# Attention stage: GpSimd's squares between two halves of the experts' weights, the root one point sooner, the layernorm chain dealt over two slots

**Profile.** How to read it: one execution, slowest core, us unless ns; L and a number is a source line. 1 busy time by engine, 2 the same in 40 slices (tenths; PEclk the granted TensorE clock), 3 DMA queues, 4 the chain that set the end, 5 groups by cost and what they waited for, 6 DMA issues and landing times. The chain is left out here.

```text
span 1618.6 us, 34136 instructions
## 1 busy us (share of the span) xinstructions
PE 1413.8 (87%) x12248; PEld 1220.7 (75%) x12248; DVE 918.5 (57%) x1994; ACT 684.9 (42%) x1260; POOL 518.9 (32%) x395
## 2 busy tenths in 40 slices
PE   6799999639989888898896699999997999999990
PEld 5688888527667666676674588888887999999990
DVE  4766675366665767657665416434434555555544
ACT  2467566313434334334342323322223555555542
POOL 0245454320333233342400000653202444444440
PEclk7699999858989799899997699999998999999995
DMA  6233421030123132231200910434208888888865
GB/s 246 82 134 130 150 72 47 27 121 14 64 69 118 38 130 78 75 116 46 74 25 20 329 52 27 153 102 146 93 23 220 235 239 235 239 234 238 233 163 214
DMA packets 101639, 204.25 MB, mean 126 GB/s; under 512 B 18496, under 2 KB 73152, under 8 KB 95296
## 3 DMA queue, kind: packets, MB, share of 16 engines
q1 hardware_dynamic: 76464, 144.92, 27.8%
q0 software_dynamic: 23088, 54.31, 11.7%
q10 hardware_dynamic: 2016, 4.08, 0.7%
HBM read 144.72 MB, written 58.55 MB: 126 GB/s over the span
## 5 line engine op out<-in xcount | busy, mean ns | idle before, releaser
L2111 PE MATMUL e_ps<-e_xhl,e_whl 128*128 128x256 f32 x1872 | 248.2, 282 | 4.8 <-DMA e_whl<-wlo 4.8
L2111 PEld LDWEIGHTS e_ps<-e_xhl,e_whl 128*128 128x128 f32 x1872 | 233.0, 189 | 5.4 <-issue 5.4
L1700 PE MATMUL d_ps<-d_xhl,d_whl 128*128 128x512 f32 x768 | 192.8, 400 | 5.6 <-DVE d_whl L1771 5.6
L1700 PEld LDWEIGHTS d_ps<-d_xhl,d_whl 128*128 128x128 f32 x768 | 143.9, 193 | 35.1 <-issue 6.0
L2008 POOL DMA_INDIRECT xs<-e_y,e_slot_id x78 | 121.8, 1562 | 83.6 <-ACT e_y L2038 68.7
L1222 ACT ACTIVATE c_qf<-c_cf,c_fc 128x512 f32<-128x512 f32 x64 | 46.1, 721 | 221.5 <-DVE c_cf L1367 221.4
L344 POOL TENSOR_TENSOR b_hhl<-b_h,b_hhl 128x512 fp32r<-128x512 f32 x64 | 94.3, 1476 | 138.2 <-ACT b_hhl L571 112.1
L2091 PE MATMUL e_ps<-e_whl,e_ghl 128*128 128x256 f32 x936 | 137.7, 282 | 0.5 <-DVE e_ghl L2186 0.5
L2174 DVE TENSOR_TENSOR e_g<-e_ps,e_act_h 128x256 f32<-128x256 f32 x156 | 66.2, 425 | 115.4 <-ACT e_act_h L2052 115.4
L2091 PEld LDWEIGHTS e_ps<-e_whl,e_ghl 128*128 128x128 f32 x936 | 120.5, 188 | 0.7 <-ACT e_ghl L2062 0.7
L1875 DVE TENSOR_TENSOR d_g<-d_ps,d_act_h 128x512 f32<-128x512 f32 x64 | 44.2, 691 | 126.1 <-PE d_ps L1700 91.9
(11 more groups left out here) (302 smaller groups left out, 2654.5 us busy)
## 6 DMA issues: line engine op xcount, KB each, us to landing
e_whl<-wlo SPq DMA_DIRECT2D x39, 1024.0 KB, 5.0
e_whl<-wlo SPq DMA_DIRECT2D x39, 512.0 KB, 3.7
c_eraw<-in_expert_w POOLq DMA_DIRECT2D x24, 512.0 KB, 4.8
wlo<-c_elo POOLq DMA_DIRECT2D x24, 512.0 KB, 3.0
wall<-in_expert_w SPq DMA_DIRECT2D x8, 1536.0 KB, 8.4
xg<-b_zeros POOLq DMA_DIRECT2D x13, 780.0 KB, 4.3
e_xr<-xg SPq DMA_DIRECT2D x39, 260.0 KB, 3.9
b_xts<-in_x_t SPq DMA_DIRECT2D x14, 512.0 KB, 5.0
```

The source lines that it names most:

```text
L1700: mm = pe.matmul(ps[:, H + 2 * (m % 2) + w, :], whl[:, wp, e, lo:lo + P], xhl[:, k, xp, kd, :], start=q == 0, stop=q == 3 * KD - 1)
L2111: mm = pe.matmul(ps[:, H + m, w * SLOT:(w + 1) * SLOT], whl[:, k, wp, lo:lo + P], xhl[:, k, xp, kd, :], start=q == 0, stop=q == 3 * KD - 1)
```

**Old kernel.**

| What | Before |
|---|---|
| Time, median of 3 runs | 1609.86 us (1609.47 to 1614.75) |
| Profiled execution, its own time | 1620.2 us |
| Its span in the trace | 1618.6 us |
| TensorE busy | 1413.8 us (87%) |
| VectorE busy | 918.5 us (57%) |
| ScalarE busy | 684.9 us (42%) |
| GpSimd busy | 518.9 us (32%) |
| Granted TensorE clock, mean | 0.915 of full speed |

**Reference program.**

```python
def _features(x, omega, quad_nodes, quad_weights):
    xn = x / jnp.maximum(jnp.linalg.norm(x, axis=-1, keepdims=True), 1e-12)   # rows of a head, 16 wide
    proj = jnp.einsum('bhtd,rhdm->rbhtm', xn, omega)
    arg = jnp.clip(proj * sqrt_2s - s, -20.0, 20.0)
    feat = jnp.exp(arg) / np.sqrt(M) * sqrt(weights)                          # 64 features a head
qkv = x @ Wqkv + bqkv
qf, kf = _features(q, ...), _features(k, ...)
# causal linear attention over 16 heads, state carried from chunk to chunk of 128 rows
kv_cur = jnp.cumsum(k_ch * v_ch, axis=2) + kv_state
out = (q_ch . kv_cur) / jnp.maximum(q_ch . k_cur, 1e-06)
x = _layernorm(x + (out @ Wout + bout), axis=-1)
```

**Patch.** Per step of 1 to 6, GpSimd splits two chunks, then squares and multiplies, then splits two more; ScalarE's high parts of the latter two move from slots 3 and 4 to slots 6 and 7. FN 0 moves from slot 7, point B, to slot 6, point C; FN 2 from slot 7 C to slot 7 B; BO 1 from slot 6 C to 6 B. The Newton round that stood at point B of slot 6 is dropped from there, since slot 5 now has two and point A of slot 6 the last, which releases GpSimd. Of the layernorm chain the moments move from slot 7 to slot 6, the root's guess to point A of slot 7 and the first Newton round to its point B.

```diff
--- before.py
+++ after.py
@@ -899,8 +899,8 @@
                       3: ((A_, "BC", 1), (B_, "FQ", 0), (C_, "FQ", 1)),
                       4: ((A_, "BW", 0), (B_, "FQ", 2), (C_, "FQ", 3)),
                       5: ((A_, "BW", 1), (C_, "BO", 0)),
-                      6: ((C_, "BO", 1),),
-                      7: ((B_, "FN", 0), (C_, "FN", 2))}
+                      6: ((B_, "BO", 1), (C_, "FN", 0)),
+                      7: ((B_, "FN", 2),)}
         HI = ("FT", "FN", "BC")
         LATER = (("FT", 0), ("FT", 1), ("FQ", 0), ("FQ", 1), ("FQ", 2), ("FQ", 3), ("FN", 0), ("FN", 2))
         EARLIER = (("BO", 2), ("BO", 3), ("BC", 0), ("BC", 1), ("BW", 0), ("BW", 1))
@@ -1009,12 +1009,13 @@
         ew = routed_w.rearrange("p e n -> p (e n)")
         EN = EXPERTS * WCOLS // EC
         EPER = EN // (LAST - 1)
+        EARLY = EPER // 2
 
         @block.gpsimd
         def _(gp):
-            def split_expert_weights(i):
-
-                for c in range(EPER):
+            def split_expert_weights(i, chunks):
+
+                for c in chunks:
                     n = (i - 1) * EPER + c
                     k = c % 2
                     gp.wait_ge(ehi_ready, n + 1)
@@ -1031,7 +1032,7 @@
                     gp.wait_ge(s["res_in"], 16 * i)
                     gp.tensor_tensor(xb[:], xb[:], bo[:].unsqueeze(1).to_broadcast([P, BATCH, D]), ALU.add).then_inc(s["xb_ready"], 1)
                 if not isinstance(i, int) or 1 <= i < LAST:
-                    split_expert_weights(i)
+                    split_expert_weights(i, range(EARLY))
                 if is_step(i + 1):
                     f = i + 1
                     for half in range(2):
@@ -1045,6 +1046,8 @@
                         gp.tensor_tensor(heads(sq[:]), heads(qk[:]),
                                          nrm[:, 1, :].rearrange("p (m c h) -> p m c h", c=KD, h=HEADS1 // KD)[:, :, c].unsqueeze(3).to_broadcast(
                                              [P, 2 * BATCH, HEADS1 // KD, HD]), ALU.mult).then_inc(s["qn_ready"], 1)
+                if not isinstance(i, int) or 1 <= i < LAST:
+                    split_expert_weights(i, range(EARLY, EPER))
 
             prime(gp, [elo_ready])
             for k in range(2):
@@ -1260,8 +1263,11 @@
                     x_high(i, t, C_)
                     if first(i) and t == 2:
                         other_weights()
-                    if 1 <= t <= EPER and (not isinstance(i, int) or 1 <= i < LAST):
-                        expert_high(i, t - 1)
+                    if not isinstance(i, int) or 1 <= i < LAST:
+                        if 1 <= t <= EARLY:
+                            expert_high(i, t - 1)
+                        if t >= PAIRS - (EPER - EARLY):
+                            expert_high(i, t - PAIRS + EPER)
                 if is_step(i - 1):
                     normalise(i)
 
@@ -1419,8 +1425,16 @@
                 ch.link(ve.tensor_scalar(v, v, 1.0 / D, EPS, ALU.mult, ALU.add))
                 ch.link(ve.scalar_tensor_tensor(v, half_, 0.25, v, ALU.mult, ALU.add))
 
+            def row_root(ch):
+                ch.link(ve.tensor_scalar(smalli[:], v.bitcast(I32), 1, None, ALU.logical_shift_right))
+                ch.link(ve.tensor_scalar(r.bitcast(I32), smalli[:], -1.0, float(0x5F3759DF), ALU.mult, ALU.add))
+
+            def row_newton(ch):
+                ch.link(ve.scalar_tensor_tensor(t_, r, -0.5, r, ALU.mult, ALU.mult))
+                ch.link(ve.tensor_tensor(t_, t_, v, ALU.mult))
+                ch.link(ve.scalar_tensor_tensor(r, t_, 1.5, r, ALU.add, ALU.mult))
+
             def row_scales(ch):
-                rsqrt(ch, v, r, t_, smalli[:])
                 ve.tensor_tensor(nb, mean, r, ALU.mult).then_inc(s["stats_ready"], 1)
                 ch.end()
 
@@ -1437,7 +1451,10 @@
                         clip(*pair(i, t, 0))
                     x_evac(i, t, A_)
                     if front and t == 6:
-                        norm_newton(norm, False)
+                        norm_newton(norm, True)
+                        norm.end()
+                    if back and t == 7:
+                        row_root(rows)
                     if isinstance(i, int) and i == 0 and t == 1:
                         ve.wait_ge(s["weights_in"], WEIGHTS)
                     if pair(i, t, 1) is not None:
@@ -1445,9 +1462,8 @@
                     x_evac(i, t, B_)
                     if front and t == 5:
                         squares(norm, i + 1, 1)
-                    if front and t == 6:
-                        norm_newton(norm, True)
-                        norm.end()
+                    if back and t == 7:
+                        row_newton(rows)
                     if pair(i, t, 2) is not None:
                         new_state(*pair(i, t, 2))
                     x_evac(i, t, C_)
@@ -1456,10 +1472,13 @@
                     if front and t == 5:
                         norm_guess(norm)
                         norm_newton(norm, False)
+                        norm_newton(norm, False)
                     if back and t == 6:
                         row_stats(rows, i)
+                        row_moments(rows)
                     if back and t == 7:
-                        row_moments(rows)
+                        row_newton(rows)
+                        row_newton(rows)
                         row_scales(rows)
 
             everything(ve, body)
```

**After the run.** The kernel now needs 0.69% more time.

| What | Changed kernel |
|---|---|
| Time, median of 10 runs | 1622.21 us (1616.23 to 1628.05); the kernel before, beside it, 1609.78 us |
| Ratio to the kernel before | 1.0069, 95% interval 1.0048 to 1.0090: slower by 0.7% |
| Its span in the trace | 1627.4 us |
| Its own time | 1629.0 us, above each of the ten unprofiled ones |
| TensorE, VectorE, GpSimd busy | 1420.1, 943.4, 519.1 us (before 1413.8, 918.5, 518.9) |

A forecast was written before the change was run, and what follows sets the result against it. TensorE sets the attention stage's pace, held by a chain through VectorE. Removing VectorE's idle time saves some 5.2 us a step, 31 us in six, of which 29 us are taken off: 1581 us, range 1567 to 1597.

The forecast's parts named there:

- VectorE's idle time before the first reduction: Attention stage: VectorE idle 5.39 us a step awaiting GpSimd's squares, 30.9 us in six steps; the change was to remove it.
- TensorE's wait of 2.15 us for the clip: Attention stage: the clip behind VectorE's reduction comes late, so TensorE waits 2.15 us for it.
- GpSimd has room there: Slots 6 and 7, behind the multiplies: GpSimd was said to have time for the two moved chunks; no size given.
- the sum that takes VectorE to be bound by its own work: Last queries' end to next step's first clip: 28.9 us, 5.4 idle; without idle, some 5.2 us less a step, 31 in six.
- the likely path: The expected outcome, a faster kernel at 1581 us, chance 0.94; no loss for the turned rows in slot 6 was subtracted.
- The forecast's own account of how the kernel might get slower: Slots 5 to 7: delays of 6 us a step against 5.2 saved, giving 1615 us; chance of slower 0.02.
- 1 us more at each of four places: In the slower case, scores and turned rows wait this much longer for VectorE and GpSimd, with slots 5 and 6 rearranged.
- 2 us for ScalarE's copies: In the slower case, ScalarE's copies in slots 6 and 7 hold the exponentials another 2 us a step.
- the links of the chain that leave the turn: Turn of the step: nine layernorm links leave, but cost VectorE their time elsewhere, so worth little beside the idle time.
- the 29.7 us of TensorE's waits that the sum drew on: TensorE's waits for VectorE in that stretch, 10.5, 9.7 and 9.5 us; nearly all of the saving was to come from them.

**Why the prediction was wrong.**

The main cause of the slower kernel: the two subtractions of 128x1024 that GpSimd now makes at the end of a step run while VectorE is in its layernorm chain, and an instruction of that chain that reads two operands from SBUF, the on-chip memory of the tiles, then lasts until the subtraction is over, 2.32 us instead of 0.16 at the turn of the step. With these late subtractions cut to 16 columns the kernel took 1595.42 us, 0.9891 of the kernel before; with fills of the same length in their place, which read nothing, 1593.89 us, 0.9871; as changed it stood at 1.0069 and, measured again, at 1.0056. That is some 29 us, about what the whole change was forecast to save.

- The forecast had VectorE's idle time before the first reduction (5.39 us a step, 30.9 us in all) go, and this was right: the reduction waits 0.0 us after, and TensorE's wait of 2.15 us for the clip in slot 6 is gone. With GpSimd's and ScalarE's move made alone, slots 5 to 7 became 5.1 us shorter a step.
- The step that failed is "GpSimd has room there", and with it the sum that takes VectorE to be bound by its own work of 23.5 us (28.9 less 5.4). GpSimd had time free in slots 6 and 7, but not time in which VectorE could work beside it. VectorE's busy time rose by 24.9 us (918.5 to 943.4) with the same instructions. Some 20 us of this are twelve small instructions, two a step, each under one of the moved subtractions; 2.7 us are one instruction that ended with another work of GpSimd, the bias sum. With GpSimd's and ScalarE's move alone, 4.8 us were won instead of 31: the slots behind the turn gave 3.0 us a step back.
- A second step failed by omission: a turned half moved to slot 6 was counted as costless on the likely path. The last Newton round ends at 736.83, GpSimd's first multiply takes 1.93 us after it, and TensorE, which had nothing else in its order, stood 3.35 us instead of 1.02. With the turned rows, and the output's turn that had moved with them, back in their old slots the kernel took 1609.38 us, 0.9971 of before, 14 to 16 us better than as changed. The wait itself was not what was won, as it only moved to the turn (slots 5 to 7 took 25.5 us a step against 25.3); the gain came in slots 0 and 1, 16.6 us against 20.3. How the early wait costs time there stays open; in slot 1 the granted clock was 1.00 against 0.73.
- The forecast's own account of how the kernel might get slower had 1 us more at each of four places and 2 us for ScalarE's copies, 1615 us in all. The time came near it, at 1622, but by another way: it had nothing of VectorE being held up, and too little for the turned rows.
- With both undone (16 columns, old slots) the kernel took 1586.72 us, 28.4 us less than the kernel before, where 29 were forecast. This agreement is in part luck. Of 5.0 us a step, 3.0 came in slots 5 to 7, where the idle time was, and 2.0 in slots 0 and 1, where the forecast had put nothing: it called the links of the chain that leave the turn worth little (it counted nine links; by the diff twelve small instructions leave point C of slot 7). This run also leaves work out, so it is not a kernel to be had. And of the 29.7 us of TensorE's waits that the sum drew on, 9.5 us are for the output's turns in slot 0 (as at 755.06), behind the stretch that it added up.
- The clock added to the loss. In slot 1 VectorE is not held up and TensorE hardly waits (it was busy 10.44 of 10.44 us as changed, 9.41 of 9.51 before): the slot took 8.0 us where the granted clock was 1.00 and 10.44 where it was 0.73. In the mean of five steps it took 8.93 us before, 10.52 as changed and 8.35 with the narrow subtractions. Of the 6.1 us a step that the narrow subtractions won, 1.4 fall in slots 5 to 7 and 2.5 in slot 0, near the two hold-ups of 1.25 and 2.16 us, and 2.2 in slot 1. These are single traces, and slot 1 varies: in a second trace of the changed kernel it took 9.32 us.

On the rule behind this the Trainium skill, page "SBUF — State Buffer", section "Who interferes with whom", says that a VectorE instruction with two SBUF inputs contends with a GpSimd instruction that reads SBUF, not with one that only writes it, and that the later of the two to issue blocks until the other ends. The traces agree on both: 2.32 us under a subtraction that had started 0.04 us earlier, 0.16 us under a fill. The mask, a tensor_tensor with one operand in PSUM, the memory that TensorE writes, kept its 1.21 to 1.23 us in both kernels, also where it began under GpSimd's multiply (743.23 before).

The trace of the kernel before already had the sign. In its start-up two sums of one column follow each other on VectorE, and the one that meets GpSimd's squares takes 1.89 us instead of 0.15:

```profile
343.78 0.15 DVE L1301 TENSOR_TENSOR c_fc<-c_fc 128x1 f32<-128x1 f32 x1
343.95 1.89 POOL L1040 TENSOR_TENSOR c_sq<-c_qk 128x1024 f32<-128x1024 f32 x1 [19.94 <-DVE c_qk L1327]
343.96 1.89 DVE L1302 TENSOR_TENSOR c_fc<-c_fc 128x1 f32<-128x1 f32 x1
```

**What to carry to other kernels.**

Before work of GpSimd that reads SBUF is moved into a gap, look at what VectorE does in that gap. Here an instruction of four columns with both operands in SBUF was stopped until the GpSimd instruction ended, so a link of 0.16 us cost 2.3, and all links behind it waited too. Look in the trace of the kernel before for small VectorE instructions that already take as long as GpSimd's. Compare VectorE's busy time and the mean of each small group before and after; such a stop is booked as busy time and not as a wait. And when a producer is made to release something sooner, move its consumer only as far as the producer's whole path has moved (root, then 1.93 us of GpSimd), because the consumer stops with all that stands behind it in its order: TensorE stood 3.35 us here.

**What the runs showed of the hardware that was not expected.**

- The length of the stop was that of GpSimd's instruction and not of VectorE's: instructions of four columns and of one column waited alike, and in the step shown they ended within 0.02 us of the subtraction.
- The longest, 2.85 us at 821.04, ended with GpSimd's bias sum (821.50 + 2.37 = 823.87). By the recorded starts VectorE's instruction was 0.46 us ahead of it and was held up all the same; the starts and lengths shown for GpSimd are rough, so which was issued first stays open.
- GpSimd's fill, which only writes, let instructions with two operands pass (0.16 to 0.19 us) but stopped a tensor_scalar of four columns for 1.10 us instead of 0.17, and two behind it with it. The same section of the Trainium skill's page "SBUF — State Buffer" counts tensor_scalar among the operations that can take the port pair shared with GpSimd. The 1.10 us at 128x4 float32 fit that; that the port pair was the reason no run here shows.
- In the changed kernel the multiplies' neighbours were safe only by order: the norm's own Newton links (two operands in SBUF, 0.29 us each) all end before GpSimd's multiply starts, 736.83 against 736.92.
